# A lead-in for the first round on each engine, and an explicit order of the end with products in six banks

## What was changed

The first round gets a `lead_in` on ScalarE, VectorE and TensorE, in which its norm, convolution, projections and softplus follow each other with nothing between them; the bodies then skip those pieces (`led`). The lead-in puts the gate's two products into two of the banks of the rows, ScalarE no longer waits for the weights and for the negated decay factors before the first norm, and VectorE in place of GpSimd makes the first `delta` and `du`. The bodies start at another point of the same cycle, and some pieces stand in another order in them. After the last body that is run, the rest of each engine is written out piece by piece; there `MOVED` gives products of the last three rounds a bank of six (0 and 1 are the banks of `work`, 2 to 5 those of the rows). Experts of round 13 and round 14 stand ahead of more of the last scans there.

```diff
+PROJECT_OUT = ("project_out", 1)
+TURN_X2 = ("turn_x2", 1)
+SCORE = ("score", 1)
+HIDDEN = ("hidden", ((0, 1), (0, 1), (1, 0), (0, 0), (1, 0), (0, 1), (0, 0), (1, 0)))
+EXPERT = ("expert", (0, 1, 1, 0, 1, 1, 0, 1))
+
+LEAD_GATE = (4, 5)
+
+MOVED = {("expert", 1, 0): 5, ("expert", 1, 1): 3, ("expert", 1, 2): 2, ("expert", 1, 4): 3, ("expert", 1, 5): 2,
+         ("expert", 1, 6): 3, ("expert", 1, 7): 4, ("expert", 2, 0): 1, ("expert", 2, 1): 0, ("expert", 2, 2): 3,
...
+         ("hidden", 3, 5, 0): 1, ("project_out", 1): 0, ("project_out", 2): 0, ("score", 1): 2}
...
 
-    def __init__(self, at, loop=None):
-        self.at, self.loop = at, loop
+    def __init__(self, at, loop=None, lead=False):
+        self.at, self.loop, self.lead = at, loop, lead
         self.odd = at % 2
+
+    def led(self, ahead=1):
+
+        return self.loop is None and self.at < ahead and not self.lead
...
-    def run(eng, body, stages):
+    def run(eng, body, stages, stop):
 
         loop_first = stages + 2
-        pairs = (rounds - loop_first) // 2
+        pairs = (min(rounds, stop) - loop_first) // 2
         for i in range(loop_first):
             body(Round(i))
         with eng.Fori(0, pairs) as it:
             body(Round(loop_first, it))
             body(Round(loop_first + 1, it))
-        for i in range(loop_first + 2 * pairs, rounds + stages):
+        for i in range(loop_first + 2 * pairs, stop):
             body(Round(i))
...
         def token_bank(k):
 
-            return work[:, k, :].rearrange("p (b c) -> p b c", b=TB)
+            return bank(k).rearrange("p (b c) -> p b c", b=TB)
+
+        def bank(k):
+
+            return work[:, k, :] if k < 2 else rows[:, (k - 2) // H, (k - 2) % H, :]
+
+        def place(table, j, *at):
+
+            name = table[0], rounds - j.at, *at
+            if j.loop is None and name in MOVED:
+                return MOVED[name]
+            k = table[1]
+            for a in at:
+                k = k[a]
+            return k
 
...
                 load_late(w2[:, :, :, :], w2T.rearrange("(h p) e c -> p h e c", p=P))
 
             first_loads()
-            run(sp, round_, 6)
+            fetch_x(r[2])
+            store_c(lead)
+            for g in range(CGROUPS):
+                load_c(lead, g)
+            run(sp, round_, 7, 19)
+            load_again(r[14])
+            load_c(r[15], 2)
+            load_again(r[15])
+            load_c(r[15], 3)
+            store_out(r[12])
+            store_out(r[13])
+            store_out(r[14])
+            store_out(r[15])
             for odd in range(2):
                 sp.wait_ge(out_stored[odd], 16 * (rounds // 2))
...
+                two, three, four, five = (i.later(-k) for k in (2, 3, 4, 5))
+                add_soft(two)
+                times_u(two)
+                add_expert(five, 4)
+                outputs(three, 13)
+                outputs(three, 14)
+                add_expert(five, 5)
+                gap(four)
+                outputs(three, 15)
+                outputs(two, 0)
...
-            run(pool, round_, 5)
+
+            run(pool, round_, 5, 17)
+            add_soft(r[15])
+            times_u(r[15])
+            add_expert(r[12], 4)
+            outputs(r[14], 13)
+            outputs(r[14], 14)
+            add_expert(r[12], 5)
...
             def gate_silu(j, half):
-                if not there(j):
+                if not there(j) or j.led():
                     return
                 tables[0] = "silu"
                 act.wait_ge(gate_projected, j.count(H, half + 1))
                 wait(act, gated, j.count(1, -1))
-                nc.scalar.activation(gate[:, j.odd, half, :], work[:, GATE[half], :], ACT.Silu).then_inc(gate_ready, 1)
+                nc.scalar.activation(gate[:, j.odd, half, :], bank(LEAD_GATE[half] if j.lead else GATE[half]),
...
+            def lead_in():
+                pre_norm(lead)
+                copy_xnT(lead)
+                act.wait_ge(weights_loaded, 16 * LOADS)
+                act.wait_ge(constants_ready, CONSTANTS)
+                for half in range(H):
+                    conv_silu(lead, half)
+                skip(lead)
+                high(lead)
+                copy_bcd(lead)
+                middle(lead)
+                gate_silu(lead, 0)
+                low(lead)
+                gate_silu(lead, 1)
+                exp_tables()
+                for half in range(H):
+                    soft_parts(lead, half)
+                soft_exponential(lead)
+                soft_log(lead)
+                nc.scalar.activation(a_neg[:, :, :], a_neg[:, :, :], ACT.Exp).then_inc(a_ready, 1)
+                act.wait_ge(a_ready, 1)
+                nc.scalar.activation(a_neg[:, :, :], a_neg[:, :, :], ACT.Copy, scale=-1.0).then_inc(a_ready, 1)
+                act.wait_ge(a_ready, 2)
+
+            lead_in()
+            run(act, round_, 4, 16)
+            decay(r[14], 8)
+            decay(r[14], 9)
+            hidden(r[12], 2, 0)
+            hidden(r[12], 2, 1)
+            decay(r[14], 10)
...
+            def lead_in():
+                pre_stats(r[0])
+                dve.wait_ge(one_hot_ready, 3)
+                nc.vector.tensor_copy(select[:, :, :], one_hot[:, :].unsqueeze(2).broadcast_to(
+                    [3 * SPLIT, NS, P])).then_inc(select_ready, 1)
+                dve.wait_ge(rstd_ready[0], 1)
+                dve.wait_ge(taps_loaded, 16 * TAP_LOADS)
+                nc.vector.tensor_tensor(w_conv[:, :, :], w_in[:, 0:H * P].unsqueeze(1).broadcast_to(
+                    [P, TAPS, H * P]), taps_rows.rearrange("p (d k) -> p k d", k=TAPS),
+                    ALU.mult).then_inc(w_conv_ready, 1)
+                dve.wait_ge(w_conv_ready, 1)
+                pre_stats(r[1])
+                split_dt_weights()
+                dve.wait_ge(soft_ready, 1)
+                nc.vector.tensor_tensor(delta[:, :, :], du[:, 0], soft[:, :, :], ALU.add).then_inc(delta_ready, 1)
+                dve.wait_ge(delta_ready, 1)
+                dve.wait_ge(u_ready, H)
+                nc.vector.tensor_tensor(du[:, 0], delta[:, :, :], u[:, 0], ALU.mult).then_inc(du_ready, 1)
+
+            lead_in()
+            run(dve, round_, 6, 18)
+            inputs(r[14], 14)
+            scan(r[14], 13)
+            scan(r[14], 14)
+            top_two(r[13])
+            inputs(r[14], 15)
...
+                three, four, five, six = (i.later(-k) for k in (3, 4, 5, 6))
+                inputs(four, 14)
+                scan(four, 13)
+                scan(four, 14)
+                top_two(five)
+                inputs(four, 15)
+                inputs(three, 0)
+                scan(four, 15)
+                weight_expert(six, 6)
+                scan(three, 0)
...
+            weight_expert(r[13], 7)
+            scan(r[15], 14)
+            inputs(r[15], 15)
+            scan(r[15], 15)
+            weight_expert(r[14], 0)
+            weight_expert(r[14], 1)
+            gating(r[15])
+            weight_expert(r[14], 2)
+            weight_expert(r[14], 3)
+            residual(r[15])
+            post_stats(r[15])
+            weight_expert(r[14], 4)
+            weight_expert(r[14], 5)
+            weight_expert(r[14], 6)
+            top_two(r[15])
...
             def row_b(j, n):
-                if not there(j):
+                if not there(j) or (n < 2 and j.led()):
                     return
                 if n == 0:
                     pe.wait_ge(low_ready, j.count(1, 1))
+                if j.lead and n == 1:
+                    pe.wait_ge(gate_ready, H)
                 wait(pe, scan_done, j.count(NS, n - 1))
...
+            def lead_in():
+                pe.wait_ge(constants_ready, CONSTANTS)
+                for _ in range(WARM):
+                    nc.tensor.transpose(y_ps[:, 0, 0, :], ident[:, :], ident[:, :])
+                turn_x(lead)
+                pe.wait_ge(w_conv_ready, 1)
+                for half in range(H):
+                    convolve(lead, half, *([use_u(lead, 0)] if half and CONV[0] == CONV[1] else []))
+                pe.wait_ge(weights_loaded, 16 * LOADS)
+                project_bcd(lead)
+                project_gate(lead, 0)
+                take_high(lead)
+                project_gate(lead, 1)
+                take_middle(lead)
+                for half in range(H):
+                    delta_rank(lead, half, *([use_dt(lead, 0)] if half and DT[0] == DT[1] else []))
+                pe.wait_ge(select_ready, 1)
+                row_b(lead, 0)
+                row_b(lead, 1)
+                pe.wait_ge(dt_read, H)
+
+            lead_in()
+            run(pe, round_, 4, 16)
+            project_out(r[13], use_expert(r[12], 2))
+            row_b(r[14], 9)
+            hidden(r[12], 3, 0, use_low(r[15]))
+            sum_states(r[14], 5)
...
+            hidden(r[14], 0, 0, use_hid(r[13], 7, 0))
+            expert(r[13], 7, use_hid(r[13], 7, 1))
+            sum_states(r[15], 12)
```

(179 more changed lines are left out.)

514 lines of the change are left out of this document (353 added, 161 removed).

## The program it belongs to

```python
x = x + mamba(layernorm(x), ...)
x = x + experts(layernorm(x), ...)

def mamba(x, W_in, conv_w, conv_b, W_x, W_dt, b_dt, A_log, D, W_out):
    xi, res = split(x @ W_in)                       # 2 x 256 channels
    u = silu(causal_conv(xi, conv_w) + conv_b)      # 4 taps, by channel
    dbc = u @ W_x                                   # rank 8, B 16, C 16
    delta = softplus(dbc[..., :8] @ W_dt + b_dt)
    h[t] = exp(delta * -exp(A_log)) * h[t-1] + delta * B * u     # 16 states for each channel
    y = sum over the states of h[t] * C, + u * D
    return (y * silu(res)) @ W_out

def experts(x, gate_w, w1, w2):
    p, i = softmax of the top 2 of (x @ gate_w.T)
    return sum over e of cw[:, e] * (silu(x @ w1[e].T) @ w2[e].T)   # cw is 0 where e is not picked
```

## The kernel as it stood

| | before |
|---|---|
| time, median of 3 (lowest, highest) | 1130.36 us (1129.04, 1131.63) |
| the profiled execution | 1129.67 us, span 1127.9 us |
| granted clock of TensorE, mean | 0.974 |
| TensorE matmul (PE) busy | 1048.7 us, 93% |
| VectorE (DVE) busy | 1010.1 us, 90% |
| GpSimd (POOL) busy | 964.3 us, 86% |
| ScalarE (ACT) busy | 911.3 us, 81% |

### Profiler output for the unedited kernel

One profiled execution on the slowest core, in us unless ns is written; L12 is line 12 of the kernel. 1 busy time (PEld: TensorE's weight loads), 2 busy tenths in 40 slices (PEclk: granted clock), 3 DMA queues, 4 the chain that ended last, 5 costly groups with the idle time before them and its releaser, 6 DMA issues.

```text
span 1127.9 us, 18760 instructions
## 1 busy us (share of the span) xinstructions
PE 1048.7 (93%) x6152; PEld 759.4 (67%) x6152; DVE 1010.1 (90%) x1037; ACT 911.3 (81%) x1385; POOL 964.3 (86%) x894
## 2 busy tenths in 40 slices
PE   6567689999999999999999999999999999899897
PEld 4245556776777777777777777777677776677564
DVE  3499999999999999999999999999999999999221
ACT  3976678897989989898989989998989988865242
POOL 2468688998999999999999999999999998988533
PEclk9888889999999999999999999999999999999999
DMA  5313131301313131211213131311140313110000
GB/s 142 123 39 131 39 131 40 127 15 39 130 49 131 49 132 48 104 37 55 112 48 130 48 130 48 130 42 60 76 149 19 131 37 133 38 57 1 10 10 10
DMA packets 39761, 84.03 MB, mean 75 GB/s; under 512 B 5744, under 2 KB 30624, under 8 KB 31392
## 3 DMA queue, kind: packets, MB, share of 16 engines
q1 hardware_dynamic: 36848, 83.05, 20.2%
q10 hardware_dynamic: 2864, 0.38, 0.2%
HBM read 78.70 MB, written 4.72 MB: 74 GB/s over the span
## 4 chain that ended last, share of the span: by engine, by line
PE 70%; ACT 11%; DVE 9%; issue 7%; POOL 3%; ACTq 0%; POOLq 0%; DVEq 0%
PE work L1058 18%; PE work L1068 17%; PE y_ps L1010 14%; PE work L932 9%; DVE h L753 5%; ACT dA L641 5%; PE rows L989 4%; PE work L916 2%; DVE rows L743 2%; PE work L942 2%; ACT hid L675 2%; ACT L526 1%; PE work L1031 1%; PE work L979 1%; PE work L1048 1%
## 5 line engine op out<-in xcount | busy, mean ns | idle before, releaser
L425 POOL TENSOR_TENSOR h<-h,c_rows 128x1024 f32<-128x1024 f32 x256 | 603.9, 2369 | 60.9 <-DVE h L753 59.7
L753 DVE TENSOR_TENSOR_SCAN h<-dA,rows 128x1024 f32<-128x1024 f32 x256 | 578.1, 2275 | 0.7
L743 DVE TENSOR_TENSOR rows<-du,rows 128x1024 f32<-128x1024 f32 x256 | 307.2, 1213 | 32.2 <-POOL du L416 22.9
L641 ACT ACTIVATE dA<-delta,a_neg 128x510 f32<-128x510 f32 x512 | 325.9, 709 | 4.8 <-POOL delta L409 3.8
L1010 PEld LDWEIGHTS y_ps<-ident,h 128*128 128x128 f32 x2048 | 247.0, 145 | 47.3 <-issue 29.4
L1010 PE MATMUL y_ps<-ident,h 128*128 128x128 f32 x2048 | 274.4, 279 | 0.3 <-POOL h L425 0.3
L1068 PEld LDWEIGHTS work<-w,hid 128*128 128x128 f32 x2048 | 245.2, 193 | 40.1 <-issue 22.0
L1058 PE MATMUL work<-x2T,w 128*128 128x512 f32 x512 | 254.4, 600 | 7.2 <-ACT hid L675 4.9
L1068 PE MATMUL work<-w,hid 128*128 128x128 f32 x2048 | 252.2, 277 | 6.9 <-ACT hid L675 3.0
L675 ACT ACTIVATE hid<-work 128x512 f32<-128x512 f32 x256 | 148.0, 595 | 77.0 <-PE work L1058 75.7
L465 POOL TENSOR_TENSOR x<-x,weighted 128x512 f32<-128x512 f32 x128 | 163.5, 1277 | 39.2 <-DVE weighted L822 39.1
(11 more groups left out here) (100 smaller groups left out, 831.8 us busy)
## 6 DMA issues: line engine op xcount, KB each, us to landing
c_rows<-c_dram SPq DMA_DIRECT2D x64, 1024.0 KB, 6.6
x_in<-in_x SPq DMA_DIRECT2D x16, 256.0 KB, 2.9
x_again<-in_x SPq DMA_DIRECT2D x16, 256.0 KB, 6.2
out<-x SPq DMA_DIRECT2D x16, 256.0 KB, 2.5
w<-in_w1T SPq DMA_DIRECT2D x1, 1024.0 KB, 6.4
w<-in_w2T SPq DMA_DIRECT2D x1, 1024.0 KB, 8.5
h<-in_conv_w SPq DMA_DIRECT2D x1, 512.0 KB, 5.0
c_dram<-bcd SPq DMA_DIRECT2D x16, 32.0 KB, 1.6
```

The costliest lines, as they stand in the source:

```text
L425: nc.gpsimd.tensor_tensor(at, at, c_rows[:, n, :].unsqueeze(1).broadcast_to([P, H, T]), ALU.mult).then_inc(c_used, 1)
L641: last = nc.scalar.activation(two_seqs(dA[:, n % RING, half, :])[:, :, 1:], two_seqs(delta[:, half, :])[:, :, 1:], ACT.Exp, scale=a_neg[:, ...
L743: nc.vector.tensor_tensor(rows[:, n % 2], du[:, j.odd], rows[:, n % 2, H - 1, :].unsqueeze(1).broadcast_to([P, H, T]), ALU.mult).then_inc( ...
L753: nc.vector.tensor_tensor_scan(h[:, n % RING].rearrange("p h t -> p (h t)"), dA[:, n % RING].rearrange("p h t -> p (h t)"), rows[:, n % 2] ...
```

## On the chip

Faster: a run takes 2.2% less time than it did.

| | before | after |
|---|---|---|
| time, median | 1130.70 us (4 runs) | 1105.47 us (4 runs) |
| ratio to before, 95% interval | | 0.9776 (0.9755 to 0.9798) |
| the profiled execution, span | 1127.9 us | 1101.2 us |
| first scan begins | 44.19 us | 37.92 us |
| last scan begins | 1042.61 us | 1036.03 us |

What follows compares the result with a forecast made beforehand. VectorE's scans were taken to bound the kernel in the middle, unchanged, with time to gain before and behind them. 12 us at the start and 10 us at the end sum to 22: 1130.4 less 22 is 1108 us, range 1097 to 1121.

Steps and rivals of the forecast that it cites:

- 12 us at the start: Ahead of the first scan: it would start at 40 to 41 instead of 52.73, a gain of 12 us.
- 10 us at the end: Behind the last scan: experts moved ahead and six banks, counted as 10 us for lack of room on TensorE.
- the first scan starts at 52.73 us: Start: first scan placed at 52.73, 14.6 us behind the GpSimd sum that makes delta at 38.12.
- The claim that the second round's convolution holds up the rows: Start: the scan comes 14.6 us after delta's sum because that convolution stands ahead of the rows it needs.
- The mechanisms of the rest: Start: earlier norm, gate in its own banks, delta and du on VectorE, first rows before the next convolution; together 12 us.
- the 2 to 3 forecast: Start: ScalarE's first norm, beginning only after 11.45, would come some 2 to 3 us earlier.
- some 3 experts moved ahead of the last scan: End: the new order puts some 3 more experts ahead of the last scan, up to 12 us of products.
- fewer waits for a bank: End: six banks cut TensorE's waits for a bank; no size of its own within the 10 us.
- 15.2 us of TensorE's time as idle: End, 1040 to 1128: TensorE works 72.8 of 88 us; about 7 idle us stay for last weighting, sum and store.
- want of room ahead of the last scan: End: TensorE lacks room before the last scan for up to 12 us of products, so 10 us is counted.
- The middle, predicted unchanged: Middle: VectorE is busy 129.52 of 130 us with scans, and the change takes none of them away.
- The strongest way to a slower kernel: Middle: a new 1.7 us wait in each of 16 rounds gives back 27 us, making 1135 us; slower 0.08.

## Looking back

### Why the prediction was right in the whole and wrong in its parts

The prediction was 1108 us, from 12 us at the start and 10 us at the end; the kernel took 1105.47 us. Direction and sum held, but both terms were off by about a factor of two, and that their errors cancelled was luck.

**The main cause** of the gain is that the last products of TensorE run in six banks of PSUM and not in two. With the explicit end taken out the kernel took 1126.3 us; with the old order kept but six banks given to the products behind the scans it took 1110.7 us; with the new order kept but only two banks there it took 1118.3 us; with both, 1105.5 us. So of the 20.8 us that the end gives, the banks alone give 15.6 and the order alone 8.0. Together they give less than the 23.6 of their sum, since both fill the same idle time: behind the last scan TensorE is idle for 15.2 us with neither, 4.9 with the banks, 12.3 with the order and 5.6 with both. Each of these medians stands on four executions that lie 2 to 4 us apart, so the differences are good to 1 or 2 us.

**The start, predicted 12 us, measured 5.5** (with the lead-in alone undone the kernel took 1110.9 us). The step that failed is that the first scan starts at 52.73 us, 14.6 us behind the sum that makes `delta`. That scan was taken from the chain of waits as the first of the kernel, and was the third. VectorE's timeline has the first at 44.19 before and 37.92 after, and about 1.7 us of that difference is a higher granted clock in the traced execution after. The chain of waits shows what was on the path to the end; what it leaves out is not idle, and a "first" has to be read from the engine's own timeline. The claim that the second round's convolution holds up the rows was true before the change of the second scan, whose input waits 1.34 us for a row, and of the third. The lead-in puts the rows of two states ahead of that convolution, so after the change the second scan no longer waits for one; the third still does, and came only 6.0 us sooner. The mechanisms of the rest were right: the first norm begins at 9.83 in place of 11.67 us (1.8 us for the 2 to 3 forecast), the softplus ends at 32.7 in place of 38.1, and `delta` and `du` take 2.5 us on VectorE in place of 4.8 on GpSimd.

**The end, predicted 10 us, measured 20.8 by the run without it.** The prediction named some 3 experts moved ahead of the last scan, at up to 12 us, and fewer waits for a bank; it took 15.2 us of TensorE's time as idle, of which 7 stay, and held the whole to 10 us for want of room ahead of the last scan. Two terms of that failed. The first, the moved experts, was too large: their records say 6 us, and with the new order in two banks the kernel took 1118.3 us, 8.0 under the 1126.3 without the end. The second, the larger: "six banks cut waits for a bank" stood without a price of its own, and measured 15.6 us. The idle time was no bound for it. With six banks the idle time behind the last scan fell from 15.2 to 4.9 us, and the same 370 records were busy for 67.7 us in two banks and 62.5 us in six. An `expert` or a product like it counts 2.02 us where it stands between two waits, and 1.78 to the start of the next where one follows at once; the row of a group hardly shows this, since the mean record of an `expert` is 278 ns in two banks and 276 or 277 in six. The Trainium skill, "TensorE: Matmul & The Clock Gate", section "Step-by-step: what each phase is for", says that the drain of one matmul overlaps the fill of the next, so that a single one costs more than one in a stream. The trace agrees in kind, with the 0.24 us between the two.

The room ahead of the last scan, for which the prediction cut its count, was enough for the 6 us that were moved: between 1000 us and the end of the last scan TensorE was busy for 41.9 of 44.9 us before, and for all of 38.3 us after, and the last scan came 6.6 us sooner, about what the start gives. Whether 12 us would have fitted no run tried.

**The middle, predicted unchanged, was unchanged.** VectorE is busy for 129.0 of 130 us, as before for 129.5, and the way from first to last scan takes 998.1 us in place of 998.4. The strongest way to a slower kernel, a new wait in every reordered body, did not come about: with the explicit end undone the kernel is 0.4% faster than before, about what the lead-in explains.

Left open: how much of the order's gain is due to the moved experts and how much to a better sequence behind the scans; no run parts them. The 8.0 us of the order also hang on the choice of the two banks: with another choice of two banks for the same order the kernel took 1127.95 us and gained nothing over the 1126.3. A third choice might do better than the one that gave 8.0.

### What to carry to other kernels

At the end of a pipelined kernel buffers fall idle that the steady state needed; give them to whoever still has work. Here four free banks alone gave 15.6 us, and a better order alone 8.0. Read the cost of a scarce bank not only as idle time of TensorE, but also by how long the same product counts between two waits and in a row of products. Before two traces are compared, look at the granted clock in the stretch in question: the first scan of one and the same lead-in came 1.5 to 1.8 us later where that clock was lower.

### What the runs showed of the hardware

A stop of TensorE in the tail was followed by a lower clock. With the new order and a poor choice of two banks it stood still for 6.18 us, until 1093.2; in the stretches of that kernel around the stop the granted clock (the third figure from the end) goes from 1.00 to a mean of 0.67 behind it and back:

```profile
...
1078.00:1087.00 9.00, 8.44 (x48) 5.50 (x48) 1.93 (x15) 2.34 (x4) 2.54 (x3) 1.00 0.11 31
1087.00:1093.20 6.20, 0.03 (x1) 0.00 (x0) 0.69 (x1) 2.18 (x4) 2.59 (x7) 0.81 0.00 1
1093.20:1100.00 6.80, 6.38 (x22) 3.37 (x22) 0.43 (x1) 2.37 (x3) 1.26 (x1) 0.67 0.00 0
1100.00:1110.00 10.00, 9.98 (x58) 6.85 (x58) 1.73 (x4) 2.98 (x5) 3.81 (x3) 1.00 0.00 0
...
```

A mean of 0.67 means that part of that stretch ran at 1.2 GHz and part at 2.4 GHz. The first four records of `hidden` there count 3.78 us, where four in a row count 1.88 to 2.07 us in the tails of the runs with the end undone and with six banks.

At the start the granted clock differed between executions of the same lead-in. In three of six traces it was 1.00 between 13 and 21 us, and in three 0.79 to 0.81; the 16 records of the first convolution took 7.11 us in a trace of the first kind and 8.80 in one of the second.
